# Vision tower, first attention: unnormalised exponentials against the values, token rows normalised and turned, tails of queries and keys drained by ScalarE

### What does this kernel compute?

```python
def sparse_attn(y):                  # y: 64 images x 64 tokens x 192, NH = 12, dh = 16, WIN = 64
    nW = N // WIN
    qkv = (y @ qkv_w + qkv_b).reshape(B, nW, WIN, 3, NH, dh)
    q, k, v = (qkv[:, :, :, 0], qkv[:, :, :, 1], qkv[:, :, :, 2])
    scores = jnp.einsum('bwqhd,bwkhd->bwhqk', q, k) * dh ** (-0.5)
    a = jax.nn.softmax(scores, axis=-1)
    o = jnp.einsum('bwhqk,bwkhd->bwqhd', a, v).reshape(B, N, D)
    return o @ proj_w + proj_b
```

### Which lines change?

The values are multiplied by the plain exponentials, with the turned exponentials as the stationary operand, so that the product has tokens on partitions (128x192). VectorE multiplies it by the reciprocal sums into `heads_out`; TensorE turns that (two transposes a pair); ScalarE copies it to `oT` with the bias of the values, pair by pair. GpSimd's 128x768 multiplication is gone. TensorE's turning of the exponentials waits for the exponentials alone. The five operations that drain the tails of queries and keys from PSUM are moved from VectorE to ScalarE, where they stand behind the copy of the second pair's turned exponentials. On ScalarE each `win_exp` now stands ahead of the `win_turned` of the pair before it. Projection 1 is issued directly behind projection 0, ahead of the values of the second pair. `w_pv` has depth 1 in place of 2.

```diff
         w_zero = sem("win_values_zeroed")
         w_s, w_mx, w_sub, w_exp = (signal(f"win_{n}", 2) for n in ("scores", "max", "shifted", "exp"))
-        w_sum, w_rs, w_norm = (signal(f"win_{n}", 2) for n in ("sum", "reciprocal", "weights"))
-        w_tr, w_et, w_pv, w_o = (signal("win_transposed", 2), signal("win_turned", 2, 2),
-                                 signal("win_values", 2), signal("win_heads_out", 1, 2))
+        w_sum, w_rs = signal("win_sum", 2), signal("win_reciprocal", 2)
+        w_tr, w_et, w_pv = signal("win_transposed", 2), signal("win_turned", 2, 2), signal("win_values", 1)
+        w_norm, w_ot, w_o = signal("win_heads_normed", 1), signal("win_heads_turned", 1), signal("win_heads_out", 1, 2)
...
@@ -770,7 +773,7 @@
 
             def win_turn(i, b, p):
                 pair = 4 * (2 * i + b) + p
-                pe.wait_ge(w_norm.sem, w_norm.done(pair))
+                pe.wait_ge(w_exp.sem, w_exp.done(pair))
...
@@ -780,23 +783,27 @@
             def win_values(i, b, p):
                 pair = 4 * (2 * i + b) + p
                 pe.wait_ge(w_et.sem, w_et.done(pair))
+                pe.wait_ge(w_norm.sem, w_norm.done(pair - 1))
                 if p == 0:
                     for g in range(2):
                         pe.wait_ge(*win_item(i, b, WV + g).drained())
-                    pe.wait_ge(w_o.sem, w_o.done(2 * i + b - 1))
-                for r in range(2):
-                    img = 2 * p + r
-                    for hp in range(NH // 2):
-                        o = 32 * (hp % 4)
-                        mm = pe.matmul(PS[o:o + 32, 4 + hp // 4, WIN * img:WIN * img + WIN],
-                                       vbd[:, b, img, 32 * hp:32 * hp + 32],
+                for hp in range(NH // 2):
+                    for r in range(2):
+                        mm = pe.matmul(PS[WIN * r:WIN * r + WIN, 4, 32 * hp:32 * hp + 32],
                                        ETb[:, p % 2, P * hp + WIN * r:P * hp + WIN * r + WIN],
-                                       start=True, stop=True)
+                                       vbd[:, b, 2 * p + r, 32 * hp:32 * hp + 32], start=True, stop=True)
                 mm.then_inc(w_pv.sem, 1)
+
+            def win_turn_heads(i, b, p):
+                pair = 4 * (2 * i + b) + p
+                pe.wait_ge(w_norm.sem, w_norm.done(pair))
+                pe.wait_ge(w_o.sem, w_o.done(pair - 1))
+                pe.transpose(PS[:, 5, 0:P], heads_out[:, 0:DM], ident)
+                pe.transpose(PS[0:DT, 5, P:2 * P], heads_out[:, DM:D], ident).then_inc(w_ot.sem, 1)
 
             def win_proj(i, b, u, ending=False):
                 if u == 0:
-                    pe.wait_ge(w_o.sem, w_o.done(2 * i + b))
+                    pe.wait_ge(w_o.sem, w_o.done(4 * (2 * i + b) + 3))
                 item = win_item_proj(i, b, u, ending)
                 pe.wait_ge(*item.free())
                 w = [wproj[:, k, halves(u)] for k in range(2)]
...
@@ -815,6 +822,7 @@
                 win_scores(i, b, 0)
                 if not first:
                     win_turn(*before, 3)
+                    win_turn_heads(*before, 2)
                 if more:
                     win_qk(*behind, 0)
                 if not first:
@@ -823,6 +831,8 @@
                     win_qk(*behind, 1)
                 win_scores(i, b, 1)
                 win_turn(i, b, 0)
+                if not first:
+                    win_turn_heads(*before, 3)
                 if more:
                     win_qk(*behind, 2)
                 if first:
@@ -832,11 +842,12 @@
                 win_turn(i, b, 1)
                 if not first:
                     win_proj(*before, 0, not more)
+                    win_proj(*before, 1, not more)
+                win_turn_heads(i, b, 0)
                 win_values(i, b, 1)
-                if not first:
-                    win_proj(*before, 1, not more)
                 win_scores(i, b, 3)
                 win_turn(i, b, 2)
+                win_turn_heads(i, b, 1)
                 if more:
                     win_v(*behind, 0)
                 win_values(i, b, 2)
...
@@ -1203,12 +1216,28 @@
                 act.copy(ETb[:, p % 2, 0:512], PS[:, 2, :]).then_inc(w_et.sem, 1)
                 act.copy(ETb[:, p % 2, 512:], PS[:, 3, 0:NH * WIN - 512]).then_inc(w_et.sem, 1)
 
-            def win_heads(i, b):
-                t = 2 * i + b
-                act.wait_ge(w_pv.sem, w_pv.done(4 * t + 3))
+            def win_heads(i, b, p):
+                pair = 4 * (2 * i + b) + p
+                act.wait_ge(w_ot.sem, w_ot.done(pair))
                 for k in range(2):
-                    act.activation(oT[0:KROWS[k], k, :], PS[0:KROWS[k], 4 + k, :], ACT.Identity,
+                    act.activation(oT[0:KROWS[k], k, P * p:P * p + P], PS[0:KROWS[k], 5, P * k:P * k + P], ACT.Identity,
                                    bias=bc("v", k, KROWS[k])).then_inc(w_o.sem, 1)
+
+            def win_tails(i, b, ops):
+
+                item = win_item(i, b, WQK)
+                act.wait_ge(*item.filled())
+                for op in ops:
+                    if op == 0:
+                        ins = act.activation(qT[DT:P, b, 1, :], PS[0:DT, item.bank, :], ACT.Identity,
+                                             bias=qbias2[0:DT, 0:1], scale=float(DH) ** -0.5)
+                    else:
+                        mine = DT // DH + op - 1
+                        ins = act.activation(kbd[DT:P, b, :, HM + op - 1, :],
+                                             PS[DT:P, item.bank, :].rearrange("p (i n) -> p i n", i=IPT), ACT.Identity,
+                                             bias=kbias2[DT:P, op - 1:op], scale=kmask[DT:P, mine:mine + 1])
+                if ops[-1] == NH - HM:
+                    ins.then_inc(item.drain.sem, 1)
 
             def win_q_main(i, b):
                 item = win_item(i, b, WQ)
...
@@ -1229,31 +1258,39 @@
             def win_tile_act(i, b, first=False, more=True):
                 t = 2 * i + b
                 before, behind = win_neighbours(i, b)
+                win_exp(4 * t, 0)
                 if not first:
                     win_turned(4 * t - 1, 3)
-                win_exp(4 * t, 0)
+                    win_heads(*before, 2)
                 if more:
                     win_q_main(*behind)
+                    win_k_main(*behind, range(0, HM // 2))
+                win_exp(4 * t + 1, 1)
+                win_turned(4 * t, 0)
                 if not first:
-                    win_heads(*before)
-                if more:
-                    win_k_main(*behind, range(0, HM // 2))
-                win_turned(4 * t, 0)
-                win_exp(4 * t + 1, 1)
+                    win_heads(*before, 3)
                 if more:
                     win_k_main(*behind, range(HM // 2, HM))
                 if first:
                     win_skip(act, *behind, WK)
+                win_exp(4 * t + 2, 2)
                 win_turned(4 * t + 1, 1)
-                win_exp(4 * t + 2, 2)
+                if more:
+                    win_tails(*behind, range(0, NH - HM + 1))
+                if first:
+                    win_skip(act, *behind, WQK)
+                win_heads(i, b, 0)
+                win_exp(4 * t + 3, 3)
                 win_turned(4 * t + 2, 2)
-                win_exp(4 * t + 3, 3)
-
-            act.wait_ge(consts_ready, 5)
+                win_heads(i, b, 1)
+
+            act.wait_ge(consts_ready, 7)
             act.wait_ge(ffs[0]["down"].sem, ffs[0]["down"].done(FC * NT - 1))
             win_q_main(0, 0)
             win_k_main(0, 0, range(HM))
             win_skip(act, 0, 0, WK)
+            win_tails(0, 0, range(NH - HM + 1))
+            win_skip(act, 0, 0, WQK)
             win_tile_act(0, 0, first=True)
             win_tile_act(0, 1)
...
@@ -1530,22 +1571,6 @@
             ff_banks(ffs[0], False)
 
 
-            def win_tails(i, b, ops):
-
-                item, qk = win_item(i, b, WQK), bcols[:, _B["qk"]]
-                dve.wait_ge(*item.filled())
-                for op in ops:
-                    if op == 0:
-                        ins = dve.tensor_scalar(qT[DT:P, b, 1, :], PS[0:DT, item.bank, :], qk[0:DT, 2:3],
-                                                float(DH) ** -0.5, ALU.add, ALU.mult)
-                    else:
-                        mine = DT // DH + op - 1
-                        ins = dve.tensor_scalar(kbd[DT:P, b, :, HM + op - 1, :],
-                                                PS[DT:P, item.bank, :].rearrange("p (i n) -> p i n", i=IPT),
-                                                qk[DT:P, 2:3], kmask[DT:P, mine:mine + 1], ALU.add, ALU.mult)
-                if ops[-1] == NH - HM:
-                    ins.then_inc(item.drain.sem, 1)
-
             def win_v(i, b, g):
 
...
                 dve.wait_ge(w_exp.sem, w_exp.done(pair))
-                dve.tensor_reduce(sm12[:, p % 2, :], heads(E[:, p % 2, :]), AX, ALU.add).then_inc(w_sum.sem, 1)
```

(80 more changed lines are left out.)

### What does the profiler show before the change?

How to read it: one execution, slowest core, us unless ns; L and a number is a source line. 1 busy time by engine, 2 the same in 40 slices (tenths; PEclk the granted TensorE clock), 3 DMA queues, 4 the chain that set the end, 5 groups by cost and what they waited for, 6 DMA issues and landing times.

```text
span 1440.7 us, 21937 instructions
## 1 busy us (share of the span) xinstructions
PE 1288.1 (89%) x6946; PEld 871.1 (60%) x6946; DVE 562.7 (39%) x1423; ACT 526.0 (37%) x1046; POOL 418.7 (29%) x368
## 2 busy tenths in 40 slices
PE   5989998688888899999969999997999999999990
PEld 5975554444544455488957888886465555555550
DVE  3472111678776421167748222221122222222224
ACT  0113331555462222245423222221444544444443
POOL 1243332234332322522103772000233333333330
PEclk9998999899998899999969999998999999999995
DMA  9390000000000200000001653201332222232225
GB/s 299 130 267 1 0 0 0 1 1 1 0 0 1 81 0 0 1 2 1 2 0 41 228 187 100 76 22 63 116 42 39 41 41 42 40 44 40 40 35 179
DMA packets 55745, 79.47 MB, mean 55 GB/s; under 512 B 5472, under 2 KB 49792, under 8 KB 52480
## 3 DMA queue, kind: packets, MB, share of 16 engines
q1 hardware_dynamic: 38528, 56.58, 12.5%
q0 software_dynamic: 14624, 14.36, 6.8%
q10 hardware_dynamic: 2528, 7.62, 1.6%
HBM read 50.03 MB, written 28.51 MB: 55 GB/s over the span
## 4 chain that ended last, share of the span: by engine, by line
PE 60%; DVE 12%; ACT 5%; issue 2%; DMA 2%; POOL 0%; ACTq 0%; SPq 0%; DVEq 0%; POOLq 0%
PE PS L1075 9%; PE PS L1023 9%; PE PS L1097 8%; PE PS L1083 6%; PE PS L1034 5%; PE PS L689 4%; PE PS L699 3%; PE PS L1090 2%; PE PS L702 2%; PE PS L804 1%; DVE mem L1543 1%; PE PS L767 1%; DVE mem L1567 1%; DVE mem L1570 1%; PE PS L946 1%
## 5 line engine op out<-in xcount | busy, mean ns | idle before, releaser
L2083 POOL DMA_INDIRECT acc_rows<-mem x79 | 123.4, 1562 | 405.5 <-DVE mem L1879 315.1
L1870 DVE TENSOR_TENSOR mem<-mem,PS 128x512 f32<-128x512 f32 x79 | 54.3, 688 | 299.2 <-ACT mem L1400 299.2
L1075 PE MATMUL PS<-mem 128*128 x316 | 163.7, 600 | 5.2 <-ACT mem L1390 5.2
L1023 PE MATMUL PS<-rows_split,shared_split 128*128 128x512 f32 x640 | 165.1, 407 | 1.8 <-DVE rows_split L531 1.3
L1097 PEld LDWEIGHTS PS<-mem 128*128 128x128 f32 x632 | 101.1, 190 | 60.9 <-issue 60.9
L1023 PEld LDWEIGHTS PS<-rows_split,shared_split 128*128 128x128 f32 x640 | 120.5, 191 | 24.5 <-issue 2.2
L689 PE MATMUL PS<-x_split,ff_split 128*128 128x512 f32 x480 | 126.1, 409 | 2.1 <-issue 2.1
L1190 ACT ACTIVATE mem<-PS,mem 128x512 f32<-128x512 f32 x96 | 65.8, 689 | 167.6 <-PE PS L689 167.4
L1097 PE MATMUL PS<-mem 128*128 x632 | 124.4, 340 | 0.8 <-ACT mem L1395 0.8
L689 PEld LDWEIGHTS PS<-x_split,ff_split 128*128 128x128 f32 x480 | 87.5, 190 | 58.4 <-issue 35.8
L1395 ACT COPY mem<-PS 128x512 f32<-128x512 f32 x79 | 46.3, 586 | 170.2 <-PE PS L1090 170.2
(11 more groups left out here) (275 smaller groups left out, 2070.6 us busy)
## 6 DMA issues: line engine op xcount, KB each, us to landing
mem<-in_experts SPq DMA_DIRECT2D x12, 1152.0 KB, 9.1
mem<-in_patches SPq DMA_DIRECT2D x8, 1536.0 KB, 7.4
sorted_rows<-mem SPq DMA_DIRECT2D x1, 7742.0 KB, 33.4
mem<-sorted_rows SPq DMA_DIRECT2D x79, 98.0 KB, 1.9
mem<-in_experts ACTq DMA_DIRECT2D x4, 1152.0 KB, 9.0
acc_rows<-mem SPq DMA_DIRECT2D x8, 384.0 KB, 2.9
mem<-acc_rows SPq DMA_DIRECT2D x8, 384.0 KB, 7.4
out_dram<-mem SPq DMA_DIRECT2D x8, 384.0 KB, 2.7
```

Of the source, the lines that this page charges most:

```text
L1023: mm = pe.matmul(PS[:, 2 + 2 * (m % 2) + g, :], shs[:, w, g, P * m:P * m + P], sx[:, b, x, :], start=i == 0, stop=i == 4)
L1075: pe.matmul(PS[:, 2 * g + b, :], exT[:, b, 0, :], mem[:, bass.ds(w + MI * g, MI)], start=True, stop=False)
L2083: pool.indirect_dma_start(ACC, bass.IndirectOffsetOnAxis(ap=tokidx[:, b:b + 1], axis=0), ey[:, b, :], None, compute_op=ALU.add).then_inc(e ...
```

### What were the times without the change?

| What | Value |
|---|---|
| measured time, median of 3 (lowest to highest) | 1437.41 us (1436.58 to 1442.05) |
| the profiled execution's own time | 1442.53 us |
| its span | 1440.7 us |
| PE busy over the span | 1288.1 us, 89% |
| DVE, ACT, POOL busy over the span | 562.7 us (39%), 526.0 us (37%), 418.7 us (29%) |
| 300 to 420 us, in the attention: PE, DVE busy of 120 us | 99.86 us, 94.02 us |
| the same: ACT, POOL busy of 120 us | 59.02 us, 47.38 us |
| granted TensorE clock, 300 to 420 us, then 420 to 480 us | 1.00, then 0.84 |

### What was expected?

No single engine but a fixed order of work was taken to bound the attention. Some 6 us a tile over seven tiles made 42 us, less some 5, taken as 36: 1473 us, 8 in 10 between 1440 and 1500.

### Faster or slower?

Slower: a run takes 5.4% more time than it did.

The kernel took 1518.41 us (median of four runs, 1515.85 to 1521.6) against 1439.73 us before on the same chip: a ratio of 1.0543, 95% interval 1.052 to 1.0565, or 78.7 us more. The forecast was 1473 us.

What follows compares the result with a forecast made beforehand.

Steps and rivals of the forecast that it cites:

- No engine sets the pace, the order does: Attention, 300 to 420 us: PE busy 83%, DVE 78%, the rest waiting inside a fixed order of work.
- The drains hold projection 1: Projection 1 waits 7.2 us from the scores' end for ScalarE's five tail drains; that stretch grows from 8.7 to about 10.7 us.
- The exponential ahead of the copy costs 2.5 us a tile: The previous tile's last values, then keys and next scores, wait for the copy behind the exponential: about 2.5 us more.
- Turning the heads early costs 1 us a tile: On TensorE, turning the heads ahead of the third pair's values costs about 1 us more.
- What the change was to win: GpSimd's 1.48 us a pair, about 3 us latency before the turning, and five DVE drains a tile of up to 0.82 us.
- outlook for the other side: If ScalarE runs ahead and the tails hide, the shorter exponential-to-turning way saves 2 us a tile: about 1422 us.

### Why was the forecast right in its direction and too small in its size?

**Main cause.** The change made the kernel 78.7 us slower (1439.73 to 1518.41 us) because of where it put three pieces of work in the engines' fixed orders, and not because of the work itself. The five drains of the query and key tails stood on ScalarE behind an exponential and a copy that wait for newer scores; the copies of the turned exponentials stood behind a newer exponential; and VectorE multiplied the heads only behind a newer maximum and shift. With these three places mended and all the new work kept, the kernel took 1444.55 us against 1439.85 us before, a ratio of 1.0035. The first place mended alone gave back 38.4 us, the other two together 65.0 us. Projection 1, which the change had also moved, stayed in its new place in every run, so how much of the wait for the drains that move brought in is not shown. The Trainium skill says of the engines' queues (PSUM — Partial Sum Buffer, Engine vs sequencer instructions) that those of ScalarE and VectorE are strictly first in, first out; the trace agrees, with drains whose input was ready standing behind 3.03 us of idle ScalarE.

**No engine sets the pace, the order does.** So the forecast began, and this was right. From 300 to 420 us TensorE was busy for 83% of the time before (48.80 and 51.06 of 60 us) and for 77% after (46.23 and 45.76).

**The drains hold projection 1.** The forecast had projection 1 wait for the five drains on ScalarE. The mechanism was right and its delay well read: 7.2 us from the end of the third scores to projection 1 was forecast, and the trace has 7.16 us (421.13 to 428.29). Moving the five drains ahead of the third exponential, on the same engine, gave back 38.4 us; putting them back on VectorE gave the same time, 1480.71 us against 1480.13 us. What was mis-sized is what comes behind the wait. This is the term that failed. The forecast had the step from the third scores to the fourth grow from 8.7 to 10.7 us, which leaves 1.8 us for projection 1, the heads' turning and the values. At full clock, with the drains moved ahead, they took 2.95 us. Behind the wait they took 5.23 us, with TensorE at its lower clock for projection 1 (granted clock 0.50 from 428.30 to 431.90 us). The step was 14.03 us. To the first of the fourth scores' products it had been 8.2 us before and not 8.7 (429.80 to 438.03 us), so it grew by 5.8 us and not by 2.

**The exponential ahead of the copy costs 2.5 us a tile.** The forecast had the last values of the tile before, and the next scores with them, wait for a copy behind the exponential. This step failed as the forecast put it. The size came near, the first step grew by 2.4 us (5.5 to 7.9 us between scores), but that was in part luck, as the wait that TensorE met was another. The copy was done at 409.05 us, ahead of the values at 409.40 us, because TensorE had itself been held for 1.69 us for the multiplied heads. With the copy alone put ahead again the kernel still took 1506.11 us, 62.3 us above before.

**Turning the heads early costs 1 us a tile.** In the place that the forecast named, ahead of the third pair's values, this was well sized: the step grew from 6.5 to 7.7 us between scores. But it was seen in this place only. TensorE waited for the multiplied heads in three steps of each tile, 1.5 to 1.7 us each. The multiplication takes 0.35 us but stood behind a newer maximum and shift of 0.96 us each. Mended alone, this gave 1503.86 us (60.0 us above before), as the wait for the copy then took its place, at most 1.7 us again. Both mended, the kernel took 1453.54 us, 13.7 us above before, with the drains still where the change had put them. The forecast took one wait for each delay in turn and put the second step, from the second scores of a tile to the third, at no growth. It grew from 5.9 to 7.9 us between scores, 1.5 us of it with the clock (next paragraph).

**The clock.** The forecast had no term for it, and this is the largest one missing. From 300 to 420 us the granted clock was 1.00 before, and 0.77 and then 0.89 after, since TensorE now stood waiting 4.6 us once and 1.5 to 1.7 us three times a tile. In the kernel with the drains moved ahead, projection 1 took 1.93 us in place of 3.67, and the step from the second to the third row maximum 6.37 us in place of 7.89, though no wait in that step was touched. Projection 1 with the heads' turning and the values behind it thus saved 2.3 us (5.23 less 2.95), and the other step 1.5 us a tile: over six tiles some 23 of the 38 us that this move gave back, the shorter wait (4.64 to 1.50 us) making some 19 us. This is an estimate from one tile of each kernel, and the two parts sum to 42 and not to 38.

**What the change was to win.** The 1.48 us of GpSimd a pair are gone, and with them 2.7 us a tile that TensorE waited for it. With the orders mended this still was no gain. The values with 64 stationary columns take 3.6 us a tile in place of 2.6, the transposes of the heads add about 0.9 us, TensorE waits 2.3 us ahead of the two projections in place of 1.2 us, and 0.6 us for the multiplied heads. What was spent slightly outweighs what was won, and the tile takes 27.0 us in place of 26.2. The forecast's outlook for the other side, 1422 us with the drains hidden, reckoned with the gain and with nothing for these; the mended kernel took 1444.55 us.

**Sum.** A tile has four steps, each from one pair's scores to the next. The forecast added 2.5 us in the first step, nothing in the second, 2.0 us in the third and 1 us in the fourth, 5.5 us rounded up to 6 us a tile. The four steps grew by 2.4, 2.0, 5.8 and 1.2 us, 11.3 us a tile in all. Of the 5.8 us that the forecast lacked, the lower clock accounts for 3.8 us by the estimate above. The range of 1440 to 1500 us was built on the delays alone.

### What carries over to other kernels?

When work moves to another engine, look less at how busy that engine is than at what stands ahead of the new place: work whose input is ready should not stand behind work that waits for a newer item, above all when another engine needs it to free a buffer. Before crediting one wait with the growth of a step, look for a second that would end at nearly the same time: here two edits gave back 16 and 19 us alone and 65 us together. And give a forecast that adds pauses to TensorE a term for the clock, from rows at either level.

### What was not expected of the hardware?

TensorE's clock fell with the pauses, although TensorE was busy for over three quarters of the stretch. With waits of 4.64 us once a tile and 1.5 to 1.7 us between them, the granted clock was 0.77 to 0.89 from 300 to 420 us, and the four matmuls of projection 1, directly behind the long wait, took 3.67 us (granted clock 0.50, that is 1.2 GHz) against 1.93 us (granted clock 1.00, 2.4 GHz) in the kernel whose wait was 1.50 us. In the kernel with all three places mended, whose longest wait from 300 to 440 us was 1.5 us, the clock was 1.00, as it was in the kernel before with waits of up to 1.6 us. The Trainium skill tells of such a swing in TensorE: Matmul & The Clock Gate, HAM oscillation — how this bites in real kernels, there for waits on DMA; here the clock fell behind a wait of 4.64 us on ScalarE, and in the step before it, with no wait over 1.69 us, it was 0.78 (411.58 to 419.49 us).

Swapping the operands of the value product, from 32 stationary and 64 moving columns to 64 and 32, at the same count of 24 a pair, made it longer at full clock, from 0.64 us a pair in the kernel before to 0.89 us in the kernel after.
